# Whole attention on f32 queries and keys, each head on its own 32 rows of TensorE's array

## The chip, the cores and the metric

The kernel runs on one core of a Trainium2 chip. The metric is the time of one execution in microseconds (us), the median of several runs. A profiled execution gives a trace: for each engine every instruction with its start, its duration and what it waited for. The engines are TensorE (PE; its weight loads are listed apart as PEld), VectorE (DVE), ScalarE (ACT), GpSimd (POOL) and SyncE (SP), which issues most transfers.

## The reference

Two images of 32 x 32 tokens with 512 channels go through two layers. Layer 0 is window attention and an MLP; layer 1 is attention over all tokens of an image and then a mixture of experts. The change concerns the whole attention, cut here to what matters:

```python
qkv = xn @ w_qkv                          # 1024 tokens an image, 16 heads of 32
q = concat([q[:, :, :1], rope(q[:, :, 1:])], axis=2)      # keys the same
dots = einsum('bhqd,bhkd->bhqk', q, k) * SCALE
attn = softmax(dots, axis=-1)
out = einsum('bhqk,bhkd->bhqd', attn, v)
t = t + out_in_token_order @ w_out
```

All inputs are f32, and the maximum of each query's scores is subtracted ahead of the exponential.

## The kernel before, in words

The program runs stages one after another, each with its own tiles and semaphores (the letter ahead of a tile's name is the stage): window projections (a), window attention (b), the token stage (c), whole attention (d), then the end of layer 1 and the experts (e to h). The change touches c and d, and the helper functions that b and d shared.

**The token stage** is `proj_mlp_qkv`. It takes 4 chunks of 512 tokens in a loop of three and an unrolled last one. For each chunk TensorE does the MLP, the transposes, then for u = 0 to 7 (`QK`: four units of queries, four of keys) four f32 products into `psM` (L1388), and one product with the permutation matrix `perm` into `psR` (L1394), which rotates the unit before, and after that the values, four tiles of four products (L1399). ScalarE copies a unit out of `psM` (L1230, L1232), GpSimd multiplies the copy by the cosines (L1166), VectorE multiplies the rotated unit by the sines (L1295) and adds (L1298). The sum is then split into three bf16 pieces whose sum it is: `high` on ScalarE (L1207) and three operations on VectorE (L1300, L1302, L1304). The pieces go to DRAM, to `q1` and `k1`. ScalarE's instructions stand in one queue: the copy of unit u, then `high` of unit u-1, and after `high` of the last unit the copies of the values (L1240), which free `psM` for TensorE's next value product. On VectorE `normal2` of the next chunk stands behind unit 4.

**Whole attention** is `attention` with `G` = `Whole`. A step takes two heads of one image, 16 steps in all, four to a loop body (`SLOTS`), the last body unrolled. A head's queries and keys are two stacks of 128 rows, A and B, which hold the bf16 pieces of 32 rows each, so that A plus B sum the products of the pieces; rows 96 to 127 of stack B hold ones on the key side and, on the query side, the negated maxima of the queries as a sum of bf16 parts. The function `load` issues 14 transfers of pieces and one of values for each step, three steps ahead.

A step has 16 iterations (`F`): two groups of 512 queries by 8 blocks of 128 keys. In an iteration TensorE does, for both heads, `scores` (two bf16 products a head, A and B, into `psS`), then `weigh` of the iteration before: four f32 products of 32 columns each (`tile_position` 0, 32, 64, 96), the values of both heads and ones for the sums, into one bank `psO`. Between these stand the maxima products of the next step's two heads (`max_fill`, L744), 32 a step spread over 12 iterations by `share`: one bf16 product of stack A into one of two banks of `psM`, whose maximum over 512 keys VectorE takes (L945). At two iterations `turn` transposes the maxima (L755), and ScalarE's `place` copies them into stack B. ScalarE takes the exponential of each 128 x 512 block of scores (L859) and after each group `take` copies values and sums out of `psO` (L875, L876); VectorE inverts the sums (L977, in four parts of 128 columns), GpSimd multiplies (L915), SP stores. SP also clears a piece of `xbuf` in each step.

The queues are written out by hand: each engine's order is that of its function, and a wait at the head of an instruction holds all behind it on that engine. The first step's maxima have no step before them to lie beside: all 32 come before the first scores.

## Time and profile before

| what | value |
|---|---|
| runs | 3947.05 us median of 3 (3944.39 to 3948.41) |
| profiled execution | 3944.55 us, span of its instructions 3942.7 us |
| TensorE | busy 3472.0 us (88%), mean granted clock 0.936 |
| VectorE, ScalarE, GpSimd | busy 1275.2, 999.3 and 420.9 us |
| whole attention | first transfer issued at 1528.22, last copy out of the accumulator at 2210.59 |
| token stage | its last value product ends at 1525.1 |

Times in the rows are microseconds from the span's start. An operation is named by its source line, its engine, what it writes and reads, and its shape. A matmul's shape is rows*columns of the array and then partitions x elements of what streams through it; an f32 product of 512 columns has two records, one for each pass. A duration of a matmul runs to the end of its writing, so the distance of two starts tells what it costs the engine.

### The profile page before, as it was taken

To read this page: it belongs to the slowest core of one execution; us is meant where nothing else is said; L and a number is where in the kernel's file an instruction comes from. 1 tells how busy PE (TensorE), PEld (TensorE's weight loads), DVE (VectorE), ACT (ScalarE), POOL (GpSimd) and SP (SyncE) were. 2 spreads that over 40 slices of the span, in tenths; PEclk is the share of its full clock that TensorE was granted. 3 is DMA by queue.
4 is the path that set the end of the run, shared out by engine and by line. 5 is a ranking of instruction groups with operands and counts; after the bars stand their busy time and mean duration, and the time that the engine had idled before them with its cause. 6 is when DMAs were issued, how large, how long until landed. Compare 5 with 4: busy or idle time off the path is not lost. (4 is left out here: it accounts for less than half of the span.)

```text
span 3942.7 us, 47664 instructions
## 1 busy us (share of the span) xinstructions
PE 3472.0 (88%) x16448; PEld 1595.2 (40%) x16449; DVE 1275.2 (32%) x2245; ACT 999.3 (25%) x2002; POOL 420.9 (11%) x433
## 2 busy tenths in 40 slices
PE   6893999799989997999999799996899989998990
PEld 3452777544444442222222254443344434333440
DVE  4544666404040406767767240000000001000004
ACT  2221555312020201555555211110111111111110
POOL 1100111202020101000000013430000000000006
PEclk8996889799999997999999889998999999999995
DMA  4229777402020105223231501104846473767527
GB/s 140 112 99 213 171 163 166 173 19 80 0 80 11 48 11 128 76 76 110 78 88 58 194 0 51 56 26 160 309 154 231 154 275 126 270 240 267 212 87 259
DMA packets 261738, 509.54 MB, mean 129 GB/s; under 512 B 66360, under 2 KB 79464, under 8 KB 261581
## 3 DMA queue, kind: packets, MB, share of 16 engines
q1 hardware_dynamic: 248300, 477.29, 37.6%
q0 software_dynamic: 10240, 26.67, 2.1%
q10 hardware_dynamic: 3040, 3.44, 0.3%
q8 instruction: 104, 1.70, 0.2%
q14 instruction: 54, 0.43, 0.0%
HBM read 390.13 MB, written 127.12 MB: 131 GB/s over the span
## 5 line engine op out<-in xcount | busy, mean ns | idle before, releaser
L945 DVE TENSOR_REDUCE d_raw<-d_psM 128x1 f32<-128x512 f32 x512 | 331.5, 679 | 95.1 <-PE d_psM L744 93.6
L859 ACT ACTIVATE d_p<-d_psS 128x512 f32<-128x512 f32 x512 | 288.9, 597 | 239.4 <-PE d_psS L766 236.8
L2078 DVE TENSOR_TENSOR g_h<-g_silu,g_psU 128x512 f32<-128x512 f32 x92 | 63.2, 687 | 746.9 <-PE g_psU L1919 439.4
L784 PE MATMUL d_psO<-d_p,d_v 128*32 128x512 f32 x1024 | 270.4, 604 | 7.6 <-issue 5.3
L784 PE MATMUL d_psO<-d_p,d_ones 128*32 128x512 f32 x1024 | 269.2, 605 | 0.0
L1366 PE MATMUL c_psM<-c_xnT,c_w 128*128 128x512 f32 x512 | 223.2, 598 | 3.7 <-ACT c_xnT L1200 3.7
L744 PE MATMUL d_psM<-d_kA,d_qA 128*128 128x512 bf16 x512 | 202.4, 396 | 22.6 <-DMA d_v<-v 15.3
L1375 PE MATMUL c_psA<-c_w,c_hT 128*128 128x512 f32 x512 | 220.4, 592 | 0.0
L1919 PE MATMUL g_psG<-g_wg,g_xT 128*128 128x512 f32 x480 | 219.3, 600 | 0.0
L1968 PE MATMUL g_psD<-g_wd,g_hT 128*128 128x512 f32 x480 | 217.4, 595 | 0.0
L1919 PE MATMUL g_psU<-g_wu,g_xT 128*128 128x512 f32 x480 | 215.9, 593 | 0.0
L766 PE MATMUL d_psS<-d_qA,d_kA 128*128 128x512 bf16 x512 | 197.3, 385 | 10.2 <-issue 5.3
L766 PE MATMUL d_psS<-d_qB,d_kB 128*128 128x512 bf16 x512 | 195.9, 383 | 0.0
L2141 POOL DMA_INDIRECT h_rows<-out_e,slot x64 | 67.3, 1051 | 1184.9 <-PEq L2123 1165.7
L2031 ACT ACTIVATE g_silu<-g_psG 128x512 f32<-128x512 f32 x92 | 54.9, 597 | 515.2 <-PE g_psG L1919 413.0
L1312 DVE TENSOR_TENSOR c_x<-c_psA,c_x 128x512 f32<-128x512 f32 x16 | 11.1, 691 | 473.1 <-PE c_psA L1375 473.1
L766 PE MATMUL b_psS<-b_qA,b_kA 128*98 128x56 bf16 (+2 forms) x576 | 131.4, 249 | 27.1 <-ACT b_qC L848 11.5
L977 DVE RECIPROCAL d_sums<-d_sums 64x128 f32<-64x128 f32 x128 | 113.6, 917 | 123.4 <-ACT d_sums L876 123.4
L1366 PEld LDWEIGHTS c_psM<-c_xnT,c_w 128*128 128x128 f32 x512 | 97.9, 192 | 126.8 <-issue 125.7
L950 DVE TENSOR_REDUCE b_negmax<-b_psM 98x2 f32<-98x392 f32 (+2 forms) x224 | 114.5, 518 | 104.4 <-PE b_psM L744 101.4
L1375 PEld LDWEIGHTS c_psA<-c_w,c_hT 128*128 128x128 f32 x512 | 97.4, 190 | 122.4 <-issue 122.4
L977 DVE RECIPROCAL b_sums<-b_sums 64x196 f32<-64x196 f32 (+1 forms) x144 | 120.3, 844 | 60.4 <-ACT b_sums L876 60.4
(251 smaller groups left out, 5345.3 us busy)
## 6 DMA issues: line engine op xcount, KB each, us to landing
g_wg<-L_ffn_wg SPq DMA_DIRECT2D x32, 2048.0 KB, 12.5
g_wu<-L_ffn_wu SPq DMA_DIRECT2D x32, 2048.0 KB, 11.2
g_wd<-L_ffn_wd SPq DMA_DIRECT2D x32, 2048.0 KB, 9.6
xbuf<-d_zeros SPq DMA_DIRECT2D x16, 1280.0 KB, 6.0
g_x<-xbuf SPq DMA_DIRECT2D x33, 512.0 KB, 10.1
out_e<-g_y SPq DMA_DIRECT2D x32, 512.0 KB, 10.0
b_kA<-k SPq DMA_DIRECT2D x64, 220.5 KB
k<-a_pieces SPq DMA_DIRECT2D x8, 1323.0 KB, 4.8
```

The lines of the kernel that those rows point to most:

```text
L744: mm = pe.matmul(psM[i % 2][0:rows, j * n:(j + 1) * n], Q[p][a][x][:, q], K[p][a][x][:, k], start=(x == G.first[0]), stop=(x == G.first[-1]))
L766: mm = pe.matmul(psS[a][buf][0:G.key_rows, j * nq:(j + 1) * nq], K[p][a][x][:, G.keys(kb)], Q[p][a][x][:, G.queries(g)], start=(x == "A"), ...
L784: mm = pe.matmul(psO[at * HD:(at + 1) * HD, 0:nq], w, probs[a][buf][0:G.key_rows, j * nq:(j + 1) * nq], start=(f == 0 and j == 0), stop=(l ...
L859: act.activation(probs[a][buf][0:G.key_rows, 0:n], psS[a][buf][0:G.key_rows, 0:n], ACT.Exp).then_inc(exp_done[a], 1)
L945: dve.tensor_reduce(raw[a][:, f:f + 1], psM[i % 2][:], AX.X, ALU.max).then_inc(max_taken, 1)
L950: dve.tensor_reduce(negmax[a][0:rows, c:c + m], psM[i % 2][0:rows, 0:m * KEYS].rearrange("p (m k) -> p m k", m=m), AX.X, ALU.max, negate=T ...
L977: done = dve.reciprocal(by, by)
L1366: mm = pe.matmul(psM[m % 2][:], W1[:, c, m * P:(m + 1) * P], xnT[:, c, :], start=(c == 0), stop=(c == DC - 1))
L1375: mm = pe.matmul(psA[k % 2][:], hT[:, m, k * P:(k + 1) * P], W2[:, m, :], start=(m == 0), stop=(m == MC - 1))
L1919: mm = pe.matmul(ps[(p + u) % 2][:], xT[p][:, d, at:at + P], W[p][:, d, hf * HALF:(hf + 1) * HALF], start=(d == 0), stop=(d == DC - 1))
L1968: mm = pe.matmul(psD[:], hT[(p + u) % 2][:, i, :], WD[p][:, hf * MC + i, :], start=(hf == 0 and i == 0), stop=(hf == 1 and i == MC - 1))
L2141: pool.indirect_dma_start(got[k % AHEAD][j][:], None, scr["out_e"], bass.IndirectOffsetOnAxis(slot[:, i:i + 1], 0)).then_inc(gathered[k % ...
```

## The change

Window attention keeps the shared function, now `window_attention`, with the branches for `Whole` taken out; its instructions stay. Whole attention has its own function, `whole_attention`. It reads queries and keys as f32. A step's two heads lie on 64 partitions, slots 0 and 2 on the lower half of a tile and 1 and 3 on the upper, so each head has 32 rows of the array and the next step's two heads have the other 64 rows. Scores are one f32 product of 32 rows; the negated maxima are added by a bf16 product with ones on the same rows, ahead of it into the same bank. Each iteration does, in this order: the two products of negated maxima, a maxima product of the next step's first head, the two score products, a maxima product of the next step's second head, and the weighting of the iteration before. The maxima of the first 512 queries are transposed at iteration 11 of the step before and those of the others at iteration 3 of their own step; at the very start, after 16 of the 32 products. Values and sums of the two query groups go to the two halves of 128 partitions, inverted in eight parts of 64 columns in the next step, multiplied by GpSimd once a step and stored in two transfers. The token stage no longer splits into pieces: it stores the rotated sum as f32, and VectorE waits ahead of the multiplication by the sines for the store of the unit before last.

```diff
-                q_rows["B"], k_rows["B"] = [(q3, 0), (q3, 1), (q3, 2)], [0, 0, 1]
...
+    SLOTS, HEADS_PER_STEP, GROUPS_Q, KT = 4, 2, TOK // BANK, TOK // P
+    STEPS = IMAGES * HEADS // HEADS_PER_STEP
+    BODIES = STEPS // SLOTS
+    PAIRS = HEADS // HEADS_PER_STEP
+    ROWS = HEADS_PER_STEP * HD
+    F = GROUPS_Q * KT
+    QC = BANK // P
+    MAXES = KT * GROUPS_Q * HEADS_PER_STEP
+    PARTS = 8
+    TURN_FIRST, TURN_SECOND = 11, 3
...
+        Q, K = ([sb(f"{n}{i}", [P, TOK]) for i in range(SLOTS // 2)] for n in "qk")
+        maxQ = [sb(f"maxQ{i}", [P, TOK], BF16) for i in range(SLOTS // 2)]
...
+        raw = sb("raw", [P, GROUPS_Q, HEADS_PER_STEP, QC, 2])
+        negmax = [sb(f"negmax{g}", [P, HEADS_PER_STEP, QC]) for g in range(GROUPS_Q)]
+        maxT = [sb(f"maxT{g}", [P, QC, HEADS_PER_STEP, HD], BF16) for g in range(GROUPS_Q)]
...
+        psS = [[ctx.enter_context(nc.psum_tensor(f"d_psS{a}{i}", [P, BANK], F32)) for i in range(2)] for a in range(2)]
+        psM = [ctx.enter_context(nc.psum_tensor(f"d_psM{i}", [P, BANK], F32)) for i in range(2)]
+        psO = ctx.enter_context(nc.psum_tensor("d_psO", [P, BANK], F32))
+        psT = ctx.enter_context(nc.psum_tensor("d_psT", [ROWS, TOK], BF16))
...
+                    sp.dma_start(Q[p // 2][half, :], scr["q1"][cols, :]).then_inc(loaded[p], 16)
+                    sp.dma_start(K[p // 2][half, :], scr["k1"][cols, :]).then_inc(loaded[p], 16)
+                    sp.dma_start(V[p][:], scr["v1"][b].rearrange("(c k) d -> k c d", k=P)[:, :, bass.ds(j * ROWS, ROWS)]
+                                 ).then_inc(loaded[p], 16)
...
+                def max_fill(s, p, n):
+                    f, a = divmod(n, HEADS_PER_STEP)
+                    c, h = divmod(f, 2)
+                    r = rows(p, a)
+                    pe.wait_ge(max_taken, s * MAXES + n + 1)
+                    pe.matmul(psM[a][:], Q[p // 2][r, c * P:(c + 1) * P], K[p // 2][r, h * BANK:(h + 1) * BANK],
+                              start=True, stop=True, tile_position=(r.start, 0)).then_inc(max_full, 1)
+                def turn(s, g):
+                    pe.wait_ge(max_ready, s * GROUPS_Q + g + 1)
+                    pe.wait_ge(max_placed, s * GROUPS_Q + g + 1)
+                    pe.sem_inc(carried, 1)
+                    for c in range(QC):
+                        mm = pe.transpose(psT[:, g * BANK + c * P:g * BANK + (c + 1) * P],
+                                          maxT[g][:, c, :, :].rearrange("p a r -> p (a r)"), identb[:])
+                    mm.then_inc(max_turned, 1)
+                def minus_max(s, p, i, a):
+                    g, r = i // KT, rows(p, a)
+                    pe.wait_ge(exp_done[a], s * F + i + 1)
+                    pe.matmul(psS[a][i % 2][:], ones_b[r, :], maxQ[p // 2][r, g * BANK:(g + 1) * BANK],
+                              start=True, stop=False, tile_position=(r.start, 0))
+                def scores(p, i, a):
+                    g, kt = divmod(i, KT)
+                    r = rows(p, a)
+                    pe.matmul(psS[a][i % 2][:], K[p // 2][r, kt * P:(kt + 1) * P], Q[p // 2][r, g * BANK:(g + 1) * BANK],
+                              start=False, stop=True, tile_position=(r.start, 0)).then_inc(s_full[a], 1)
+                def weigh(s, p, i):
+                    g, kt = divmod(i, KT)
+                    for a in range(2):
+                        pe.wait_ge(exp_done[a], s * F + i + 3)
+                    if kt == 0:
+                        pe.wait_ge(o_taken, s * GROUPS_Q + g + 1)
+                    for at in range(4):
+                        a = at % 2
+                        w = V[p][:, kt, a * HD:(a + 1) * HD] if at < 2 else ones[:]
+                        mm = pe.matmul(psO[at * HD:(at + 1) * HD, :], w, probs[a][i % 2][:], start=(kt == 0), stop=(kt == KT - 1),
+                                       tile_position=(0, at * HD))
+                    mm.then_inc(o_full if kt == KT - 1 else av_done, 1)
+                def step(s, p, nxt):
+                    for i in range(F):
+                        if nxt is not None and i == 0:
+                            pe.wait_ge(loaded[nxt], loads_of[nxt])
+                        if i % KT == 0:
+                            pe.wait_ge(max_placed, s * GROUPS_Q + i // KT + 2)
+                        minus_max(s, p, i, 0)
+                        minus_max(s, p, i, 1)
+                        if nxt is not None:
+                            max_fill(s + 1, nxt, 2 * i)
+                        scores(p, i, 0)
+                        scores(p, i, 1)
+                        if nxt is not None:
+                            max_fill(s + 1, nxt, 2 * i + 1)
+                        if i:
+                            weigh(s, p, i - 1)
+                        if i == TURN_SECOND:
+                            turn(s, 1)
+                        if nxt is not None and i == TURN_FIRST:
+                            turn(s + 1, 0)
+                    weigh(s, p, F - 1)
...
+                for n in range(MAXES // 2):
+                    max_fill(0, 0, n)
...
+                turn(0, 0)
+                for n in range(MAXES // 2, MAXES):
+                    max_fill(0, 0, n)
...
+                def place(s, p, g):
+                    half = slice(p % 2 * ROWS, (p % 2 + 1) * ROWS)
+                    act.wait_ge(max_turned, s * GROUPS_Q + g + 3)
+                    act.copy(maxQ[p // 2][half, g * BANK:(g + 1) * BANK], psT[:, g * BANK:(g + 1) * BANK]).then_inc(max_placed, 1)
...
+                def take(s, p, g):
+                    half = slice(g * ROWS, (g + 1) * ROWS)
+                    act.wait_ge(o_full, s * GROUPS_Q + g + 1 + GROUPS_Q)
+                    if g == 0:
+                        act.wait_ge(o_ready, s + 1)
+                    act.copy(weighed[p % 2][half, :], psO[0:ROWS, :])
+                    act.copy(sums[p % 2][half, :], psO[ROWS:2 * ROWS, :]).then_inc(o_taken, 1)
+                def step(s, p, nxt):
+                    for i in range(F):
+                        for a in range(2):
+                            act.wait_ge(s_full[a], s * F + i + 1)
+                            used(s, i, a)
+                            act.activation(probs[a][i % 2][:], psS[a][i % 2][:], ACT.Exp).then_inc(exp_done[a], 1)
+                        if i == KT:
+                            take(s, p, 0)
+                        if i == TURN_SECOND:
+                            place(s, p, 1)
+                        if nxt is not None and i == TURN_FIRST:
+                            place(s + 1, nxt, 0)
+                    take(s, p, 1)
...
+                def reduce(s, n):
+                    f, a = divmod(n, HEADS_PER_STEP)
+                    c, h = divmod(f, 2)
+                    g, c = divmod(c, QC)
+                    dve.wait_ge(max_full, s * MAXES + n + 1)
+                    dve.tensor_reduce(raw[:, g, a, c, h:h + 1], psM[a][:], AX.X, ALU.max).then_inc(max_taken, 1)
+                def split(s, g):
+                    base = 2 * (s * GROUPS_Q + g)
+                    dve.wait_ge(max_taken, s * MAXES + (g + 1) * (MAXES // 2) + 2)
+                    dve.tensor_reduce(negmax[g][:], raw[:, g], AX.X, ALU.max, negate=True).then_inc(raw_step, 1)
+                    dve.wait_ge(raw_step, base + 1)
+                    dve.wait_ge(max_turned, s * GROUPS_Q + g + 1)
+                    high = maxT[g][:, :, :, 0].rearrange("p c a -> p a c")
+                    dve.tensor_copy(high, negmax[g][:]).then_inc(raw_step, 1)
+                    dve.wait_ge(raw_step, base + 2)
+                    dve.tensor_tensor(maxT[g][:, :, :, 1].rearrange("p c a -> p a c"), negmax[g][:], high, ALU.subtract).then_inc(max_ready, 1)
+                def invert(s, p, part):
+                    n = BANK // PARTS
+                    by = sums[p % 2][:, part * n:(part + 1) * n]
+                    dve.wait_ge(o_taken, (s + 1) * GROUPS_Q + 1)
+                    done = dve.reciprocal(by, by)
+                    if part == PARTS - 1:
+                        done.then_inc(inv_ready, 1)
+                def step(s, p, nxt):
+                    for i in range(F):
+                        if nxt is not None:
+                            reduce(s + 1, 2 * i)
+                            reduce(s + 1, 2 * i + 1)
+                            if i % KT == KT - 1:
+                                split(s + 1, i // KT)
+                        if 1 <= i <= PARTS:
+                            invert(s - 1, (p - 1) % SLOTS, i - 1)
...
-                        sp.wait_ge(split_step, ck * (3 * QK) + 3 * u + 3)
-                        dst = scr["q1" if u < QK // 2 else "k1"][:, bass.ds(b * D + u % (QK // 2) * P, P), cols]
-                        sp.dma_start(dst.rearrange("s p n -> p s n"), pieces[u % 2][:]).then_inc(p_stored[u % 2], 16)
+                        sp.wait_ge(sum_ready, ck * QK + u + 2)
+                        sp.dma_start(scr["q1" if u < QK // 2 else "k1"][bass.ds(b * D + u % (QK // 2) * P, P), cols],
+                                     turned[u % 2]).then_inc(p_stored[u % 2], 16)
...
-                def high(ck, u):
-                    act.wait_ge(sum_ready, ck * QK + u + 2)
-                    act.wait_ge(p_stored[u % 2], ck * (16 * QK // 2) + 16 * (u // 2) + 16)
-                    place = 0 if u < QK // 2 else K_PLACE[0]
-                    act.copy(pieces[u % 2][:, place, :], turned[u % 2]).then_inc(high_ready, 1)
...
-                        if u:
-                            high(ck, u - 1)
-                    high(ck, QK - 1)
...
-                    s, r = turned[u % 2], rest
-                    place = (0, 1, 2) if u < QK // 2 else K_PLACE
-                    high, mid, low = (pieces[u % 2][:, place[j], :] for j in range(3))
-                    base = ck * (3 * QK) + 3 * u
+                    s = turned[u % 2]
                     dve.wait_ge(r_full, ck * QK + u + 1)
+                    dve.wait_ge(p_stored[u % 2], ck * (16 * QK // 2) + 16 * (u // 2) + 16)
                     dve.tensor_tensor(s, psR[u % 2][:], sin[:], ALU.mult).then_inc(r_taken, 1)
                     dve.wait_ge(r_taken, ck * QK + u + 3)
                     dve.wait_ge(cos_done, ck * QK + u + 2)
                     dve.tensor_tensor(s, s, by_cos[u % 2], ALU.add).then_inc(sum_ready, 1)
-                    dve.wait_ge(high_ready, ck * QK + u + 1)
-                    dve.tensor_tensor(r, s, high, ALU.subtract).then_inc(split_step, 1)
-                    dve.wait_ge(split_step, base + 1)
-                    dve.tensor_copy(mid, r).then_inc(split_step, 1)
-                    dve.wait_ge(split_step, base + 2)
-                    dve.tensor_tensor(low, r, mid, ALU.subtract).then_inc(split_step, 1)
...
-    attention(nc, t, scr, Whole, spent)
+    whole_attention(nc, t, scr, spent)
...
```

## Rows read from the trace of the kernel before

**Rows 1.** The page, costliest groups: count | busy us, mean ns | idle before, releaser.
```profile
L945 DVE TENSOR_REDUCE d_raw<-d_psM 128x1 f32<-128x512 f32 x512 | 331.5, 679 | 95.1 <-PE d_psM L744 93.6
L859 ACT ACTIVATE d_p<-d_psS 128x512 f32<-128x512 f32 x512 | 288.9, 597 | 239.4 <-PE d_psS L766 236.8
L977 DVE RECIPROCAL d_sums<-d_sums 64x128 f32<-64x128 f32 x128 | 113.6, 917 | 123.4 <-ACT d_sums L876 123.4
L1366 PEld LDWEIGHTS c_psM<-c_xnT,c_w 128*128 128x128 f32 x512 | 97.9, 192 | 126.8 <-issue 125.7
```
**Rows 2.** Windows: busy us (instructions) of PE, PEld, DVE, ACT, POOL; clock; DMA.
```profile
1540.00:1565.00 25.00, 20.11 (x40) 4.00 (x40) 21.63 (x38) 1.00 (x1) 0.00 (x0) 0.50 1.11 236
...
1600.00:1640.00 40.00, 39.04 (x244) 11.68 (x240) 28.19 (x47) 22.18 (x39) 2.52 (x2) 1.00 0.31 94
```
**Rows 3.** Timeline of TensorE, one iteration: start us, us, instruction [idle before].
```profile
1801.39 0.38 PE L744 MATMUL d_psM<-d_kA,d_qA 128*128 128x512 bf16 x1
1801.70 0.62 PE L784 MATMUL d_psO<-d_p,d_v 128*32 128x512 f32 x2
1801.71 0.62 PE L784 MATMUL d_psO<-d_p,d_ones 128*32 128x512 f32 x2
1802.15 0.60 PE L784 MATMUL d_psO<-d_p,d_v 128*32 128x512 f32 x2
...
1802.70 0.39 PE L744 MATMUL d_psM<-d_kA,d_qA 128*128 128x512 bf16 x1
1802.93 0.38 PE L766 MATMUL d_psS<-d_qA,d_kA 128*128 128x512 bf16 x1
1803.14 0.38 PE L766 MATMUL d_psS<-d_qB,d_kB 128*128 128x512 bf16 x1
```
**Rows 4.** Timeline of TensorE where transposes stand ahead of a weighting.
```profile
1727.83 0.62 PE L784 MATMUL d_psO<-d_p,d_ones 128*32 128x512 f32 x2
1727.88 0.22 PE L755 MATMUL d_psT<-d_ident,d_maxT 128*32 128x128 bf16 x1
```
**Rows 5.** Timeline of ScalarE: copies out of the accumulator, a step apart.
```profile
1794.51 0.58 ACT L875 COPY d_weighed<-d_psO 64x512 f32<-64x512 f32 x1 [0.72 <-PE d_psO L784]
...
1834.64 0.58 ACT L875 COPY d_weighed<-d_psO 64x512 f32<-64x512 f32 x1 [0.72 <-PE d_psO L784]
...
2177.59 0.58 ACT L875 COPY d_weighed<-d_psO 64x512 f32<-64x512 f32 x1
...
2210.01 0.58 ACT L875 COPY d_weighed<-d_psO 64x512 f32<-64x512 f32 x1 [1.27 <-PE d_psO L784]
```
**Rows 6.** Timeline of SP and TensorE at the start of whole attention.
```profile
1528.22 0.35 SPq L692 DMA_DIRECT2D d_ident<-const_ident_bf  x1
...
1535.21 0.43 SPq L684 DMA_DIRECT2D d_v<-v  x1
...
1540.38 1.03 PE L744 MATMUL d_psM<-d_kA,d_qA 128*128 128x512 bf16 x2 [15.28 <-DMA d_v<-v]
...
1567.26 0.61 PE L766 MATMUL d_psS<-d_qA,d_kA 128*128 128x512 bf16 x1 [1.17 <-ACT d_qB L848]
```
**Rows 7.** Timeline of TensorE, rotations, values, transposes of chunks one, three, four.
```profile
948.00 1.02 PE L1394 MATMUL c_psR<-c_hT,c_perm 128*128 128x512 f32 x2
...
971.18 1.04 PE L1355 MATMUL c_psT<-c_ident,c_z 128*128 128x128 f32 x8
...
1324.90 1.02 PE L1394 MATMUL c_psR<-c_hT,c_perm 128*128 128x512 f32 x2
...
1340.17 9.81 PE L1399 MATMUL c_psM<-c_w_qkv,c_zT 128*128 128x512 f32 x16 [5.15 <-ACT c_hT L1240]
1349.82 1.04 PE L1355 MATMUL c_psT<-c_ident,c_z 128*128 128x128 f32 x8
...
1509.39 1.98 PE L1394 MATMUL c_psR<-c_hT,c_perm 128*128 128x512 f32 x4
1511.21 13.90 PE L1399 MATMUL c_psM<-c_w_qkv,c_zT 128*128 128x512 f32 x32
```

More of the change, by code:

```diff
@@ L543, in raster, with window_attention @@
             out.rearrange("p (r c) -> p r c", c=SIDE)[:, y:y + r, x:x + c]
[L546 to L584 removed]
+def window_attention(nc, t, scr, G):
     V = G.name
@@ L607, in share @@
         lots = 2 * F1
-        start = 2 if whole else 0
-        fills = F - 2 - start
-        a, b = (-(-lots * max(0, min(x - start, fills)) // fills) for x in (f, f + 1))
+        fills = F - 2
+        a, b = (-(-lots * min(x, fills) // fills) for x in (f, f + 1))
         return range(a, b)
@@ L752, in turn @@
                     for c in range(NQ):
-                        q = slice(c * P, (c + 1) * P) if whole else G.max_part(c)[0]
+                        q = G.max_part(c)[0]
                         rows = q.stop - q.start
```

239 lines of the change are left out of this document (155 added, 84 removed).

## The prediction

> **What bounds the kernel now.** Start with the page's busy tenths: TensorE is at 8 or 9 in nearly every slice, so the question in each stage is what TensorE does there and where it stops. The diff touches two stages, the token stage (letter c) and whole attention (letter d). The windows answer places the bound of attention: in 40 us of its steady part TensorE is busy 39.04 us at granted clock 1.00, VectorE 28.19, ScalarE 22.18 [rows 2]. So a step costs what TensorE's instructions cost, and ScalarE's copies out of the accumulator, one step apart, give its length: 1834.64 - 1794.51 = 40.13 us; the last step, which has no next heads to take maxima of, has 2210.01 - 2177.59 = 32.42 [rows 5]. The timeline of one iteration [rows 3] shows the price list. A bf16 product of 512 columns takes 0.21 to 0.22 us from start to start. The four f32 products of the weighting, each on 32 columns of the array, run side by side: all four first passes start at 1801.70 and 1801.71, their second passes at 1802.15, 0.45 later. From the start of the last bf16 product to the first one behind the weighting pass 1.31 us; less its own 0.22 that is 1.09 for a weighting with the change of tile shape on both sides. In the token stage the timeline shows TensorE standing 5.15 us for ScalarE [rows 7].
>
> **The change part by part.** *Scores and maxima.* Before, a step has 64 bf16 score products and 32 bf16 maxima products on all rows. After, each of its 16 iterations has two bf16 products of the negated maxima, two f32 score products and two f32 maxima products, six in all, on four row groups of 32 rows: the two heads at hand on two groups (0.23 bf16 and then two f32 passes each), the two next heads on the others (two passes each). A lone f32 pass of 512 columns takes 0.43 (32 of them in 13.90 us from 1511.21 on) [rows 7]. The trace before has no two products on different row groups at once. Bounds for the block of six: side by side, 0.23 + 0.45 + 0.43 = 1.11, the longest group; one behind the other, 2 x 0.22 + 8 x 0.43 = 3.88. I take 1.11, since the nearest row, four column tiles, shows four f32 products in 0.88 where one alone takes 0.86 [rows 3]. With the 1.09 of the weighting an iteration is 2.20, and 16 are 35.2. I price the change between row tiles and column tiles like that between full array and column tiles; that too no row shows, and 0.1 more in each would be 0.2 an iteration, 51 us in all 256.
>
> *Around the block.* VectorE's maximum of one product is 0.679 [rows 1], 1.36 an iteration, plus eight reciprocals a step on 64 columns instead of 128: between half of 0.917 and all of it [rows 1]; I take half, 0.46, because the columns halve. 1.82 is still under 2.20, but the second maxima product waits for the bank that the second maximum frees, about 0.25 into the next block, and everything behind it in TensorE's queue, the weighting first, waits with it: 0.03 an iteration, 0.5 a step (1.3 if the reciprocals do not shrink, 12 us in all). Four transposes, twice a step, in a third tile shape: 0.3 each, 0.6. Three stalls get worse because iterations get shorter. Behind the eighth weighting ScalarE does two exponentials (0.597 each, rows 1) and then two copies of 0.58 [rows 5] before the accumulator is free; they end about 3.7 after that iteration's start and TensorE would be there at 3.4: 0.4. The last weighting waits for its own exponentials: 0.5. At the head of a step an iteration without weighting brings the maxima products closer together than VectorE's maxima: 0.5. The three small operations that turn maxima into bf16 pairs add 0.3. Sum of a step: 35.2 + 0.5 + 0.6 + 1.7 = 38.0, against 40.1: 2.1 less, in 15 steps **-31.5**. Gaps at the loop's back edge I leave as they are. In the last step the products of next heads are gone but the block is not shorter: 35.2, 0.3 for its one set of transposes and 1.3 of stalls are 36.8 against 32.4, **+4.4**.
>
> *Start of attention.* Before, the first head pair has 15 loads, issued from 1528.22 on, the last at 1535.21, and the first product runs at 1540.38 [rows 6]. After, it has three, issued by about 1530; with the same 5.2 us from the value load's issue to the first product the first product runs at 1535.4: **-5.0**. The eight memsets on VectorE that lay beside the loads go too, so nothing else is late. Then come 32 maxima products before any score: 26.9 us before (1540.38 to 1567.26), set by VectorE at 0.69 each, while the granted clock stays at 0.50, the 1.2 GHz level, with TensorE busy 20.1 of 25 us by the profile's count [rows 2]. An f32 product there has two passes of 0.86. With two banks the chain is product, maximum, product: 2 x 0.86 + 0.21 until it is written + 0.69 + 0.1 for two signals = 2.7 for a pair of heads, 16 times, plus 1.4 for the split and the transposes now put in the middle: 44.6, **+17.7**. At full clock the pair would be 0.86 + 0.16 + 0.69 + 0.1 = 1.8 and the whole 30.3, +3.4. I take the slow one, since what stood there before did not raise the clock.
>
> *Token stage.* The six operations that split each rotated query or key into three bf16 pieces go (one on ScalarE, three on VectorE, with their semaphores). In three of four chunks ScalarE's copy of a value tile stands behind such a piece, which waits for VectorE, and TensorE waits for the copy: 5.15 us at 1340.17, after which 16 passes take 9.81 instead of half of 13.90, because the clock fell during the wait [rows 7]. From the second-last rotation product to the next transposes such a chunk takes 1349.82 - 1324.90 = 24.9, the first chunk 971.18 - 948.00 = 23.2; the last chunk, which does not stall, runs 1.82 to its first value product and 32 passes of 0.43 behind, 15.5. The gain is 9.4 and 7.7; with the mean for the chunk between, **-25.6**. What hides the rest: per unit VectorE keeps two operations of 0.69 where TensorE needs 4.3. The wait added in front of VectorE's multiplication, that the store of the unit before last has landed, is released in some 5 us (as the value load, rows 6) where it has 8.6; if not, the rotation's bank is late and TensorE with it. If ScalarE's copies stay late for another reason, this whole term is lost.
>
> *At no cost.* SP's loads go from 15 to 3 a step and the output store from one to two, three steps ahead of use; POOL's two products of 64 rows become one of 128 rows behind the reciprocals, where SP's store waits for it and nobody else until the end.
>
> Sum against the profiled execution: 3944.55 - 25.6 - 5.0 + 17.7 - 31.5 + 4.4 = 3904.6; the median of the runs shown is 2.5 above that execution, so **3907**.
>
> **The rivals.**
>
> *Weights are not loaded under a product of the same rows (slower).* An f32 load of 128 columns takes 0.192 [rows 1]. If it has to wait until the product before it has left its row group, the group is 0.23 + 2 x (0.19 + 0.43) = 1.47, 0.36 more an iteration, 92 in 256: 3999. It decides from 0.15 an iteration on, where 39 us of gain are gone. Against it: in the token stage f32 passes follow each other on the same rows every 0.43 with a 0.19 load for each, so the load is hidden. For it: no row shows this in a 32-row tile. The Trainium skill (TensorE: Matmul & The Clock Gate, Part 3: Packing small matmuls, What overlaps and what doesn't) states that a load overlaps running products only when the row group differs. By that rule the time is this rival's; the token stage's passes disagree with it.
>
> *Products start strictly in program order (slower).* Then the second pass of a maxima product, stuck behind its first, holds up the scores: passes start at 0, 0.45, 0.88, 1.31 and 1.74 and the block ends at 2.17, 1.06 more; in 240 iterations 254, and 7 in the last step: 4168. Against it: in [rows 4] weightings, which the program issues behind the eight transposes, start at 1727.83, before the last transpose at 1727.88, so tiles of different columns overtake each other. The same section of the skill states that products start and end in program order; this case's rows contradict it for column tiles, and for row tiles they say nothing.
>
> *A little of everything.* Tile changes or starts cost 0.05 to 0.25 an iteration more than priced: 3920 to 3971. The new pair of shapes, never seen here, speaks for it.
>
> *The clock rises in the opening maxima.* 14 less: 3893. For it: products of two heads now run at once there. Against it: 25 us of these maxima stayed at 0.50 [rows 2].
>
> That VectorE or ScalarE becomes the bound is out: a step asks 32 x 0.68 + 8 x 0.46 + 1.2 = 27 of VectorE, 32 x 0.6 + 6 x 0.58 = 23 of ScalarE.
>
> **How the numbers follow.** Forecast with the slow opening 0.38, with the fast one 0.20, a little of everything 0.15, unhidden loads 0.15, program order 0.12. A change under 0.2% (8 us) can't be told from none. Below 3939 lie the first two and a third of the next: faster 0.62; between, 0.06; slower 0.32. The likeliest case alone has 3880 to 3925 (0.05 an iteration either way, and the fast opening). The range that holds 8 in 10 leaves out program order and some edges: 3868 (fast opening and the block 0.1 shorter) to 4030 (unhidden loads and 0.1 more an iteration).
>
> **What would show it.** In the timeline of an iteration the six products start within some 20 ns on four groups and the weighting begins 1.2 us later; a step is 38 us by the accumulator copies, the last 37. In the opening the clock row reads 0.50 and it lasts 45 us. In the token stage no value product waits for ScalarE and no slow passes follow. Second passes that start only when another group's have ended show program order; gaps of 0.2 between a group's passes show unhidden loads. Steps at 40 us or more make the prediction wrong.

## The result: 0.63% faster, less than forecast

The changed kernel takes 3920.1 us (median of 4 runs, 3916.4 to 3927.4), the kernel before, in the same comparison, 3945.8. The ratio is 0.9937, with a 95% interval of 0.9922 to 0.9953. The forecast was 3907, its likeliest case 3880 to 3925. The profiled execution took 3916.87 us against 3944.55 before, 27.7 less; the stages below are compared between these two.

The page of the changed kernel, busy times and costliest groups (count, busy us, mean ns, idle before and its releaser):

```profile
PE 3467.5 (89%) x17344; PEld 1602.1 (41%) x17345; DVE 1159.6 (30%) x2148; ACT 954.5 (24%) x1970; POOL 403.1 (10%) x417
...
L1206 DVE TENSOR_REDUCE d_raw<-d_psM 128x1 f32<-128x512 f32 x512 | 329.9, 686 | 238.5 <-PE d_psM L1034 238.5
...
L1151 ACT ACTIVATE d_p<-d_psS 128x512 f32<-128x512 f32 x512 | 277.8, 595 | 250.6 <-PE d_psS L1058 249.5
...
L1034 PEld LDWEIGHTS d_psM<-d_k,d_q 32*128 32x128 f32 x1024 | 129.8, 194 | 63.5 <-DVE d_raw L1206 48.6
```

VectorE's maximum and ScalarE's exponential cost what they did [rows 1]. The last line is of TensorE's weight loads for the maxima products (L1034): they sit idle 63.5 us in all, 48.6 of it ended by VectorE's maxima (L1206). That alone does not show that TensorE stands still, since a load can wait while other products run. Before, the same loads sat idle for longer (groups of us 1560 to 2212):

```profile
L744 PEld LDWEIGHTS d_psM<-d_kA,d_qA 128*128 128x128 bf16 x484 | 46.8, 97 | 164.0 <-DVE d_raw L945 139.2
```

Whether a wait for VectorE costs anything is read from single iterations, further down.

Windows of the changed kernel (busy us and instructions of PE, PEld, DVE, ACT, POOL; clock; DMA): the opening's maxima, a steady stretch, and a stretch behind each of the loop's two jumps.

```profile
1509.78:1556.33 46.55, 41.28 (x69) 15.50 (x70) 19.91 (x33) 0.58 (x1) 0.00 (x0) 0.50 0.22 37
1640.00:1680.00 40.00, 39.34 (x311) 11.93 (x314) 26.82 (x49) 21.79 (x40) 1.27 (x1) 1.00 0.21 60
1717.60:1724.40 6.80, 6.48 (x30) 1.95 (x26) 3.04 (x5) 3.45 (x5) 0.00 (x0) 0.50 0.00 1
1878.00:1884.80 6.80, 6.25 (x28) 1.95 (x26) 2.89 (x5) 3.41 (x5) 0.00 (x0) 0.50 0.00 0
```

The opening takes 46.55 us at clock 0.50, where [rows 2] and [rows 6] had 26.88. The steady part looks like that of before: TensorE all but full, clock 1.00.

ScalarE's copies out of the accumulator (timeline), the answer to [rows 5]:

```profile
1636.86 0.58 ACT L1143 COPY d_weighed<-d_psO 64x512 f32<-64x512 f32 x1 [1.27 <-PE d_psO L1071]
...
1675.34 0.58 ACT L1143 COPY d_weighed<-d_psO 64x512 f32<-64x512 f32 x1 [1.27 <-PE d_psO L1071]
...
1713.80 0.58 ACT L1143 COPY d_weighed<-d_psO 64x512 f32<-64x512 f32 x1 [1.27 <-PE d_psO L1071]
...
1757.92 0.58 ACT L1143 COPY d_weighed<-d_psO 64x512 f32<-64x512 f32 x1 [1.27 <-PE d_psO L1071]
...
2148.37 0.58 ACT L1143 COPY d_weighed<-d_psO 64x512 f32<-64x512 f32 x1 [1.27 <-PE d_psO L1071]
...
2184.26 0.58 ACT L1143 COPY d_weighed<-d_psO 64x512 f32<-64x512 f32 x1 [1.27 <-PE d_psO L1071]
```

A step is 1675.34 - 1636.86 = 38.48 us (before 40.13, forecast 38.0), the last one 35.89 (before 32.42). The step that holds the loop's jump is 1757.92 - 1713.80 = 44.12, 5.6 above its neighbours; the other such step is 44.63. Before, these two were 44.13 and 43.36.

Two iterations on TensorE (timeline), the answer to [rows 3]:

```profile
1742.58 0.39 PE L1051 MATMUL d_psS<-d_maxQ,d_ones_b 32*128 32x512 bf16 x2
1742.58 0.71 PE L1034 MATMUL d_psM<-d_k,d_q 32*128 32x512 f32 x2
1742.81 0.59 PE L1058 MATMUL d_psS<-d_q,d_k 32*128 32x512 f32 x2
1743.12 0.61 PE L1034 MATMUL d_psM<-d_k,d_q 32*128 32x512 f32 x2
1743.23 0.59 PE L1058 MATMUL d_psS<-d_q,d_k 32*128 32x512 f32 x2
1743.76 0.62 PE L1071 MATMUL d_psO<-d_p,d_v 128*32 128x512 f32 x2
...
1744.75 0.39 PE L1051 MATMUL d_psS<-d_maxQ,d_ones_b 32*128 32x512 bf16 x2
1744.76 0.69 PE L1034 MATMUL d_psM<-d_k,d_q 32*128 32x512 f32 x1
1744.98 0.59 PE L1058 MATMUL d_psS<-d_q,d_k 32*128 32x512 f32 x2
1745.09 0.79 PE L1034 MATMUL d_psM<-d_k,d_q 32*128 32x512 f32 x2
1745.41 0.59 PE L1058 MATMUL d_psS<-d_q,d_k 32*128 32x512 f32 x2
1745.62 0.59 PE L1034 MATMUL d_psM<-d_k,d_q 32*128 32x512 f32 x1
1746.14 0.62 PE L1071 MATMUL d_psO<-d_p,d_v 128*32 128x512 f32 x2
```

In the first iteration the four row groups start together at 1742.58 (two products of the negated maxima, two maxima products) and the weighting follows 1.18 later. In the second, only one maxima product (x1) starts with the block; the other comes at 1745.09, 0.33 late, and the weighting 1.39 after the block's start. The iterations alternate like this, 2.17 and 2.38 us from weighting to weighting. VectorE's two maxima of the first iteration's products (timeline):

```profile
1743.74 1.29 DVE L1206 TENSOR_REDUCE d_raw<-d_psM 128x1 f32<-128x512 f32 x2 [1.23 <-PE d_psM L1034]
```

They run one after the other and end at 1745.03; the late product starts 0.06 behind.

Stage by stage (us, from the traces; the 15 steps run from the first step's first product to the copy that ends step 14):

| stage | before | after | measured | forecast |
|---|---|---|---|---|
| token stage | 768.7 | 741.1 | -27.5 | -25.6 |
| its end to the first attention product | 15.3 | 12.0 | -3.3 | -5.0 |
| opening maxima | 26.9 | 46.6 | +19.7 | +17.7 |
| 15 steps | 610.3 | 592.0 | -18.3 | -31.5 |
| last step | 32.4 | 35.9 | +3.5 | +4.4 |
| all else | | | -1.8 | 0 |

Nearly the whole difference to the forecast lies in the 15 steps. Rows two to five, the attention, add up to +1.6 where -14.4 was forecast. So the attention itself gained nothing: the kernel is faster by what the token stage saved. Three questions followed: whether the token stage gained for the reason given, what sets the opening, and what the steps lose.

### The profile page after: what moved, and what is told of

Same layout as the page of the kernel before. It is cut to its first block and busy times, and to the rows that moved or that the text cites. A ratio compares the mean times of both kernels' runs of the same rounds, so it can differ in the third digit from the quotient of the medians.

```text
span 3915.1 us, 48881 instructions
## 1 busy us (share of the span) xinstructions
PE 3467.5 (89%) x17344; PEld 1602.1 (41%) x17345; DVE 1159.6 (30%) x2148; ACT 954.5 (24%) x1970; POOL 403.1 (10%) x417
## 5 line engine op out<-in xcount | busy, mean ns | idle before, releaser
L1206 DVE TENSOR_REDUCE d_raw<-d_psM 128x1 f32<-128x512 f32 x512 | 329.9, 686 | 238.5 <-PE d_psM L1034 238.5
L1034 PE MATMUL d_psM<-d_k,d_q 32*128 32x512 f32 x1024 | 367.3, 682 | 22.2 <-DMA d_v<-v 12.0
L1151 ACT ACTIVATE d_p<-d_psS 128x512 f32<-128x512 f32 x512 | 277.8, 595 | 250.6 <-PE d_psS L1058 249.5
L1058 PE MATMUL d_psS<-d_q,d_k 32*128 32x512 f32 x1024 | 267.9, 601 | 0.0
L1034 PEld LDWEIGHTS d_psM<-d_k,d_q 32*128 32x128 f32 x1024 | 129.8, 194 | 63.5 <-DVE d_raw L1206 48.6
L2149 PEld LDWEIGHTS g_psG<-g_wg,g_xT 128*128 128x128 f32 x480 | 88.5, 190 | 126.0 <-issue 126.0
## 6 DMA issues: line engine op xcount, KB each, us to landing
g_wu<-L_ffn_wu SPq DMA_DIRECT2D x32, 2048.0 KB, 11.8
g_wd<-L_ffn_wd SPq DMA_DIRECT2D x32, 2048.0 KB, 13.6
```

Source lines behind the costliest of these rows:

```text
L1034: pe.matmul(psM[a][:], Q[p // 2][r, c * P:(c + 1) * P], K[p // 2][r, h * BANK:(h + 1) * BANK], start=True, stop=True, tile_position=(r.sta ...
L1058: pe.matmul(psS[a][i % 2][:], K[p // 2][r, kt * P:(kt + 1) * P], Q[p // 2][r, g * BANK:(g + 1) * BANK], start=False, stop=True, tile_posit ...
L1151: act.activation(probs[a][i % 2][:], psS[a][i % 2][:], ACT.Exp).then_inc(exp_done[a], 1)
L1206: dve.tensor_reduce(raw[:, g, a, c, h:h + 1], psM[a][:], AX.X, ALU.max).then_inc(max_taken, 1)
L2149: mm = pe.matmul(ps[(p + u) % 2][:], xT[p][:, d, at:at + P], W[p][:, d, hf * HALF:(hf + 1) * HALF], start=(d == 0), stop=(d == DC - 1))
```

## The experiments

**The token stage: the splitting put back, whole and in part.**

```diff
+ act.wait_ge(sum_ready, ck * QK + u + 2)              # both
+ act.copy(pieces[u % 2][:, place, :], turned[u % 2])  # both
...
+ dve.wait_ge(high_ready, ck * QK + u + 1)             # both; in the second kernel ahead of the product with the sines
+ dve.tensor_tensor(r, s, high, ALU.subtract)          # the first kernel only
+ dve.tensor_copy(mid, r)                              # the first kernel only
+ dve.tensor_tensor(low, r, mid, ALU.subtract)         # the first kernel only
```

With all of it:

> The changed kernel with the whole splitting of queries and keys put back into its token stage: the rounding to bf16 on ScalarE and the three operations on VectorE, their pieces thrown away, the f32 values stored as in the changed kernel. Theory (the 27.5 us that the token stage lost are the stall that the splitting made): the stage goes from 741.1 us back to 764 to 770, and the kernel is 23 to 29 us slower than the changed one, about 3944. Rival (the stage gained from what the change stores and moves, not from the splitting): the stage stays below 748 and the kernel within 7 us of 3917 to 3920.

With ScalarE's rounding alone:

> The changed kernel with ScalarE's rounding to bf16 alone put back, with its wait for VectorE's sum, and without the three operations of VectorE. Theory (ScalarE's queue only passed on the lateness that VectorE's three operations made): the token stage stays within 3 us of 741.1 and the kernel within 3 us of the changed one. Rival (the .62 us on ScalarE and its place in that queue are the stall themselves): the stage goes back to 760 us or more, the kernel is about 20 to 27 us slower than the changed one.

The groups of the value products within the token stage (busy us, mean ns, idle before and its releaser): the changed kernel,

```profile
L1629 PE MATMUL c_psM<-c_w_qkv,c_zT 128*128 128x512 f32 x128 | 55.6, 592 | 0.0
```

with all the splitting back,

```profile
L1651 PE MATMUL c_psM<-c_w_qkv,c_zT 128*128 128x512 f32 x128 | 62.5, 647 | 14.5 <-ACT c_hT L1489 14.5
```

and with ScalarE's part alone:

```profile
L1640 PE MATMUL c_psM<-c_w_qkv,c_zT 128*128 128x512 f32 x128 | 56.4, 594 | 0.6 <-ACT c_hT L1487 0.4
```

The whole splitting brings back 14.5 us of waiting for ScalarE, and products of 647 ns instead of 592 (another 3.3 us stand ahead of the rotation products); the stage takes 768.9 us and the kernel 3945.6 (ratio to before 0.9998, 0.9986 to 1.001). The gain of this stage is the stall that the splitting made. ScalarE's part alone gives 744.7 us and a kernel of 3920.9. The stage is 3.6 us longer, a little more than the 3 allowed, but the rival's 20 are not there. So ScalarE is only where the wait shows: it comes late when VectorE's three operations stand beside its rounding. (These three without the rounding, whose result they need, were not run.)

**The opening: more banks.**

```diff
- pe.wait_ge(max_taken, s * MAXES + n + 1)
- pe.matmul(psM[a][:], ...
+ if n >= 6: pe.wait_ge(max_taken, n - 6 + 3)          # in the opening only
+ pe.matmul([psM[0], psM[1], psS[0][0], psS[1][0], psS[0][1], psS[1][1]][n % 6][:], ...
...
```

> The changed kernel with the 32 maxima products that open the attention going through six PSUM banks instead of two. Theory A (in the opening each product waits for the maximum that frees its bank, two banks deep, and TensorE stands at half clock): at half clock the products alone bound it, 16 pairs of 1.72 us, so the opening goes from 46.6 us to 27 to 30 us and the kernel gains 16 to 19 us, about 3900. Theory B (the denser products also bring the clock back to 2.4 GHz): VectorE's 32 maxima of .69 us bound it, 22 to 25 us, and the kernel gains 21 to 25 us, about 3895. Rival (the rows of the heads, not the banks, keep the products apart): no change, 46 us and 3917 to 3920.

The window of its opening:

```profile
1512.88:1543.18 30.30, 28.55 (x68) 10.92 (x68) 21.40 (x37) 0.58 (x1) 0.00 (x0) 0.50 0.29 52
```

The opening falls to 30.3 us with TensorE busy 28.55 of them, and the clock stays at 0.50. That is theory A: the two banks held the products apart. The attention as a whole is 17.1 us shorter. The kernel takes 3910.0 (ratio 0.9916, 0.9900 to 0.9933), not about 3900: in its profile the other stages, which run the same code, are 5 us longer.

**The opening: products ahead of it.**

```diff
+ for n in range(6):
+     pe.matmul(psO[0:HD, :], ones[:], zeros[:], start=True, stop=True, tile_position=(0, 0))
  pe.wait_ge(loaded[0], 48)
```

> The changed kernel with six f32 products of constants set ahead of the wait for the first loads of the attention, where TensorE stands idle for 12.0 us. Theory (the opening is at half clock because of that pause, and would keep 2.4 GHz if entered with it): the opening goes from 46.6 to about 31 us, the kernel gains about 15 us. Rival (the clock falls in the opening by its own sparse products, whatever comes ahead): the opening stays at 44 to 47 us and the kernel within 3 us of 3917 to 3920.

Two windows of it, the opening with 0.9 us behind it, and the 6.7 us around its beginning:

```profile
1508.99:1555.00 46.01, 41.80 (x71) 14.89 (x70) 21.18 (x35) 0.58 (x1) 0.00 (x0) 0.53 0.20 35
1505.30:1512.00 6.70, 5.92 (x16) 1.65 (x15) 1.29 (x2) 0.00 (x0) 0.00 (x0) 1.00 1.13 209
```

The added products did raise the clock, to 1.00 from 1505.2 on, but it fell again at 1512.0, three us into the opening, and stayed at 0.50. The opening still takes 45.1 us (1508.99 to 1554.12) and the kernel 3916.5 (0.9927, 0.9911 to 0.9944). So the rival holds: a high clock at its start does not last through the opening's own products.

**The opening: the idle rows kept busy.**

```diff
+ for k, bank in ((2, psO), (3, psS[1][1])):      # after each pair of maxima products
+     pe.matmul(bank[:], zeros[k * HD:(k + 1) * HD, 0:P], zeros[k * HD:(k + 1) * HD, :],
+               start=True, stop=True, tile_position=(k * HD, 0))
...
```

> The maxima products of the opening through five PSUM banks, and beside each pair of them two f32 products of zeros on the 64 rows that stand idle in the opening (rows 64 to 127), into other banks. Theory (the opening stays at half clock, even when its products are dense as in the kernel with six banks, because only two of the four groups of rows work): the clock is 1.00 in the opening after its first microseconds, VectorE's maxima bound it, 22 to 26 us against 30.3, and the kernel gains 4 to 8 us on the one with six banks, about 3900 to 3903. Rival (the added products change nothing in the clock, or they hold back the maxima products): opening at 30 us or longer, kernel 3905 to 3915.

A window of its opening:

```profile
1516.00:1536.00 20.00, 17.39 (x126) 8.54 (x121) 19.30 (x37) 0.58 (x1) 0.00 (x0) 1.00 0.26 46
```

With products on all four row groups the clock reads 1.00 from 1516.0 to 1536.5. VectorE is busy 19.30 of 20 us, so it is now the bound, and the opening takes 22.9 us (1512.79 to the first product of a step at 1535.66). The kernel takes 3893.3 us (0.9862, 0.9844 to 0.9880), less than the 3900 to 3903 expected. From the first product to the end of the first step it takes 24.5 us less than the changed kernel; with six banks and no products of zeros that was 17.2.

**The steps: shorter maxima.**

```diff
- dve.tensor_reduce(raw[...], psM[a][:], AX.X, ALU.max)
+ dve.tensor_reduce(raw[...], psM[a][:, 0:BANK // 2], AX.X, ALU.max)
```

> The changed kernel with each maximum taken over 256 of the 512 keys in its bank; the other half of each maximum is left out, all products stay. Theory (in a step every other block of six products is some .2 us longer, since the second maxima product waits there for VectorE's two maxima of .69 us one after the other): with shorter maxima every iteration takes 2.17 us as the short ones do, a step goes from 38.3 to 36.6 to 37.0 us, the 15 steps give 20 to 25 us and the opening another 3 to 8; the kernel is 23 to 33 us faster than the changed one, about 3890. Rival (the long iterations are TensorE's own, by the order of the passes in the row groups): steps stay at 38.3, only the opening gains, 3912 to 3917.

One iteration of it on TensorE (timeline):

```profile
1783.35 0.39 PE L1051 MATMUL d_psS<-d_maxQ,d_ones_b 32*128 32x512 bf16 x2
1783.35 0.71 PE L1034 MATMUL d_psM<-d_k,d_q 32*128 32x512 f32 x2
...
1785.52 0.39 PE L1051 MATMUL d_psS<-d_maxQ,d_ones_b 32*128 32x512 bf16 x2
1785.53 0.71 PE L1034 MATMUL d_psM<-d_k,d_q 32*128 32x512 f32 x2
```

Both maxima products (x2) now start with every block, the regular iterations are all 2.17 us, and a step is 36.91 us by the copies, against 38.48. Kernel: 3891.3 us (0.9865, 0.9847 to 0.9883). The long iterations are VectorE's doing. Not all of the 1.6 us a step is theirs: a step of the changed kernel has six of them, 0.2 each, and its head shrinks too, where the first weighting comes 3.56 us after the first block's start, and 3.03 with shorter maxima.

**The steps: the second bank freed by ScalarE.**

```diff
+ act.wait_ge(max_full, (s + 1) * MAXES + 2 * i + 2)
+ act.copy(aside[i % 2][:], psM[1][:]).then_inc(copied, 1)     # ahead of the two exponentials
...
+ pe.wait_ge(copied, (s - 1) * F + n // 2 + 1)                 # the second bank's product waits for the copy
...
- dve.tensor_reduce(raw[...], psM[a][:], AX.X, ALU.max)
+ dve.tensor_reduce(raw[...], (psM[0] if a == 0 else aside[n // 2 % 2])[:], AX.X, ALU.max)
```

> The changed kernel with the second maxima bank of each iteration copied by ScalarE into SBUF, ahead of its two exponentials, so that the bank comes free after one copy of .58 us and not after two maxima of .69; VectorE takes that maximum from the copy; nothing is left out. Theory (a block waits every other time for the second bank): the bank is free 1.75 us after the block starts, iterations are 2.17 us, a step 36.7 to 37.5 us against 38.3 to 38.5, the kernel 13 to 25 us faster than the changed one, 3895 to 3905. Rival (ScalarE becomes late: per iteration 1.76 of 2.17 us, and the six copies of .58 us that a step has besides push the exponentials behind the products that need them): steps at 38.3 or longer, kernel 0 to 20 us slower than the changed one.

The group of the weighting's products, us 1760 to 2140: this kernel,

```profile
L1076 PE MATMUL d_psO<-d_p,d_v 128*32 128x512 f32 x634 | 167.7, 606 | 15.2 <-ACT d_p L1164 8.4 <-ACT d_sums L1155 6.7
```

and the changed one:

```profile
L1071 PE MATMUL d_psO<-d_p,d_v 128*32 128x512 f32 x624 | 165.1, 606 | 1.6
```

Both theories hold in part. The regular iterations are 2.17 us, as with shorter maxima. But a step is 37.87 us, 0.6 under the changed kernel and above the 36.7 to 37.5 expected, because around ScalarE's copies out of the accumulator the weighting now waits for it: 15.2 us of idle time in this stretch instead of 1.6. The attention is 6.5 us shorter; the kernel takes 3916.9 us (0.9928, 0.9913 to 0.9944), which can't be told from the changed one and misses the 3895 to 3905 expected.

**The row groups: maxima products on the rows of the heads at hand.**

```diff
- max_fill(s + 1, nxt, 2 * i)
+ max_fill(s + 1, nxt, 2 * i, p)      # rows and data of heads p, not nxt; 2 * i + 1 the same
```

> The changed kernel with each maxima product of a step put on the 32 rows of the head at hand (and on its data, so the maxima of the next two heads are left out, those of the heads at hand are taken again), in the place of the rows of the next two heads; the number, order and waits of the products stay. Theory (the block of six products takes 1.1 us because four groups of rows work side by side): two groups then hold .23 + 4 x .43 us each, a block is about 1.95 us, an iteration .75 to .95 us longer, the 15 steps together 180 to 230 us longer, the kernel about 4100 to 4150. Rival (a product of few rows is short whatever group it is on, and the array takes products of one group side by side as well): within 10 us of 3917 to 3920.

One iteration on TensorE (timeline):

```profile
2201.16 0.39 PE L1052 MATMUL d_psS<-d_maxQ,d_ones_b 32*128 32x512 bf16 x2
2201.39 0.59 PE L1035 MATMUL d_psM<-d_k,d_q 32*128 32x512 f32 x1
2201.40 0.69 PE L1059 MATMUL d_psS<-d_q,d_k 32*128 32x512 f32 x1
2201.82 0.59 PE L1035 MATMUL d_psM<-d_k,d_q 32*128 32x512 f32 x1
...
2203.31 0.62 PE L1072 MATMUL d_psO<-d_p,d_v 128*32 128x512 f32 x2
```

On one row group the passes follow each other: 0.23 behind the bf16 product, then 0.43 apart. The weighting starts 2.15 after the block, where it is 1.18 with four groups. An iteration is 3.14 us, a step 51.0, 12.5 more, 188 in 15 steps as expected. The kernel is still slower than expected: 4218 us (1.0703, 1.0672 to 1.0735), since the clock stood at 0.50 for long stretches. A window of the second to the fourth step, and one from behind the first jump on:

```profile
1655.00:1800.00 145.00, 144.52 (x848) 58.11 (x848) 76.67 (x130) 59.19 (x108) 3.79 (x3) 1.00 0.17 50
1807.80:1903.40 95.60, 95.60 (x297) 33.12 (x296) 26.89 (x46) 21.59 (x39) 1.26 (x1) 0.50 0.09 25
```

Behind the jump TensorE is busy throughout, on two row groups in the blocks, at half clock for 96 us. With four groups the same stretch lasted 6.8 us. The clock also stayed at 0.50 from the opening until 1650.8, through the whole first step (97.1 us, against 42.1), and for 20 us behind the second jump. These three stretches make up the other 91 of the 279 us between the two profiled executions. In between, the same products ran at 1.00, as the first window shows: in the steps two groups kept the high clock once they had it. What brought it back after 96 us in one place and after 20 in another is open.

**The jumps: loops written out.**

```diff
- with pe.Fori(0, BODIES - 1) as it:      # and the same on the other four engines
+ for it in range(BODIES - 1):
```

> The changed kernel with the loops of the whole attention written out on all five engines, so that nothing jumps back between its 16 steps. Theory (the jump costs TensorE some 3 us of pause and, by the fallen clock after it, as much again): the two long steps of 44.1 and 44.6 us become 38.3 to 38.5 as the others, the kernel is 9 to 13 us faster than the changed one, about 3907. Rival (what is paid there is the fetching of instructions, which straight code has to do too): pauses stay, at these or other places, and the kernel is within 4 us of 3917 to 3920 or slower.

TensorE's first product behind a jump in the changed kernel (timeline, idle time in brackets),

```profile
1716.67 0.39 PE L1051 MATMUL d_psS<-d_maxQ,d_ones_b 32*128 32x512 bf16 x2 [2.92 <-issue]
```

and ScalarE's copies at the same place with the loops written out:

```profile
1673.67 0.58 ACT L1143 COPY d_weighed<-d_psO 64x512 f32<-64x512 f32 x1 [1.27 <-PE d_psO L1071]
...
1711.99 0.58 ACT L1143 COPY d_weighed<-d_psO 64x512 f32<-64x512 f32 x1 [1.27 <-PE d_psO L1071]
...
1750.32 0.58 ACT L1143 COPY d_weighed<-d_psO 64x512 f32<-64x512 f32 x1 [1.27 <-PE d_psO L1071]
```

All steps are 38.3 us, the two long ones too, and the clock stays at 1.00 from 1562.7 to 2173.7. The attention is 13.6 us shorter, the kernel takes 3897.3 us (0.9877, 0.9859 to 0.9895). One thing more goes with the loops: in the changed kernel ScalarE loads a table, 1.28 us, ahead of the first exponential of each loop body. TensorE is not seen to wait for it there: behind the first jump the exponentials end at 1720.64, and the weighting, which stands behind a half-clock pass of 1720.51, follows at 1721.49. The whole gain is more than the stage explains: in the profiled executions 7 us of the rest lie in the experts' stage, which runs the same code and lies between 1143 and 1156 us in the profiles of this study. Why it does is open, and it means that a few us between two kernels of this study need not come from the attention.

**Together.** The opening of five banks with the idle rows busy, and the loops written out:

> The opening of five banks with products of zeros on the idle rows, and the loops of the whole attention written out, together. If the two gains are of different stretches, as the traces of each alone say, they add: 24.5 us in the opening and 13.7 us from the jumps and the steps, 38 us off the changed kernel, 3879 to 3885. Rival (the clock that the opening keeps up is paid for later, by a fall in another place): less than 30 us, 3890 or more.

It takes 3884.0 us (0.9854, 0.9839 to 0.9869). The attention is 38.9 us shorter than in the changed kernel, so the gains add; the kernel as a whole is 36 us faster. With ScalarE's copy of the second bank as well:

> The same, and the second maxima bank copied by ScalarE as well. If the copy shortens the steps by .8 to 1.7 us, another 12 to 25 us: 3855 to 3872. If ScalarE becomes late by it, 3880 or more.

It takes 3877.1 us (0.9834, 0.9821 to 0.9847), the least of all kernels tried; the copy is worth 6.4 us of attention here, half of the least expected.

## Why the prediction held in sign and missed in size

The sign came from the token stage: the attention's four terms, -14.4 together in the forecast, came to +1.6. Only the 15 steps missed by more than 2 us.

*Token stage, -25.6 against -27.5.* Right in cause and nearly in size, shown by the splitting put back.

*Start of attention, -5.0 against -3.3.* The value load is issued at 1502.50 and the first product runs at 1509.78, 7.3 us later; I carried over 5.2 from [rows 6]. The step that failed is that the load lands as fast as before; in the other runs of this code it took 5.5 to 7.6.

*Opening, +17.7 against +19.7.* Mechanism and clock as forecast: half clock, and a chain of product, maximum, product over two banks, which six banks removed. What was mis-sized is the pair of heads, 2.7 forecast and 2.85 measured (1509.78 to 1512.63, the starts of the first two pairs). The rival with the clock risen is out. I took the slow clock because it stood there before; that in the opening products on two row groups stay at 0.50 even when they are packed, I did not foresee.

*15 steps, -31.5 against -18.3.* Here the forecast failed, in three terms of its sum that make the missing 13 us: 12 plain steps, two with a jump, and the first. The 12 plain steps took 38.44 on average, not 38.0, which is 5. The two steps with a jump took 44.1 and 44.6, 11.8 above two plain ones of 38.47; before, theirs was 7.2 above. The line "Gaps at the loop's back edge I leave as they are" set this difference, 4.6 us, at nothing; with the plain steps' miss in them the two are 5.5 over. The pause itself grew little, from 2.83 to 2.92 us at the first jump and from 2.50 to 3.29 at the second. These rows show it in the kernel before (timeline, first product behind each jump and the first weighting that follows):

```profile
1731.78 0.61 PE L766 MATMUL d_psS<-d_qA,d_kA 128*128 128x512 bf16 x1 [2.83 <-issue]
...
1735.53 0.62 PE L784 MATMUL d_psO<-d_p,d_v 128*32 128x512 f32 x2 [0.41 <-ACT d_p L859]
...
1895.96 0.39 PE L766 MATMUL d_psS<-d_qA,d_kA 128*128 128x512 bf16 x1 [2.50 <-issue]
...
1899.29 0.62 PE L784 MATMUL d_psO<-d_p,d_v 128*32 128x512 f32 x2 [1.42 <-ACT d_p L859]
```

What grew most is the price of the clock's fall behind it: 6.8 us at half clock behind each jump now, 3.4 behind the first and none behind the second before. If all of such a stretch is TensorE's, half of it is lost, 6.8 against 1.7. With the 0.9 of the pauses that makes 6.0. Against it stand the 1.8 that the weightings behind the jumps waited for ScalarE before (0.41 and 1.42, with the table load of 1.28 ahead of the exponentials), which are gone: 4.2 by this estimate, where 4.6 was found. And the first step, which I took to gain 2.1 like the rest, was 0.6 longer (42.1 against 41.5), 2.7 over: the clock came back 7.7 us into it (1564.0) instead of 3.6 (1570.9).

*A step inside.* The block and the weighting were priced at 2.20 and took 2.17: 0.5 a step less than forecast. What was mis-sized most is the wait for the second bank, 0.5 forecast and 1.2 measured, six long iterations of 0.2. I had seen it coming, but let a lateness of 0.25 lengthen the block by 0.03. In fact the product comes 0.33 late, its own first pass takes 0.53 (1745.09 to 1745.62), not 0.45, and the block ends 0.21 later, in every other iteration. (The first passes of the maxima products take as long in the short iterations, 1742.58 to 1743.12.) The rest, transposes and stalls, was forecast at 2.3 and is 2.6 (38.48, less 16 x 2.17 and 1.2); the stall at the step's head, forecast at 0.5, is part of it. The reciprocals, taken at 0.46, are 0.54, within the bounds given.

*Last step, +4.4 against +3.5.* Right in kind: with the maxima products gone the block is not shorter.

*Rivals.* Loads are hidden under passes of the same row group: the scores' first passes start at 1742.81, their second at 1743.23, 0.42 apart, and the load between them, 0.19 long, starts at 1742.81 too, under the first pass. The Trainium skill (TensorE: Matmul & The Clock Gate, Part 3: Packing small matmuls, What overlaps and what doesn't) states that a load overlaps running products only when the row group differs; the trace disagrees, and the measurement decides. Program order is out too: the scores' first passes (1742.81) start before the second passes of the maxima product ahead of them in the program (1743.12). The same section of the Trainium skill states that products start and end in program order; here different row groups overtake each other. "A little of everything" fits the time, 3920, but not the cause: its extra 0.05 to 0.25 for tile changes is not there.

## What to carry to other kernels

A wait that only comes late every other iteration is still a term of the sum: take the second of two banks that are filled together and emptied one after the other, compare the moment it is free with the next fill, and follow the lateness through the whole block. When products become narrower in rows, look again at every stretch where the clock may fall, since a pause of the same length can cost more behind it. Where the wait shows up (ScalarE's copy in the token stage) need not be where it is made: put the suspects back one at a time.

## What the runs showed of the hardware that was not expected

A busy TensorE did not always have the high clock. In the opening, products on two row groups, packed to 28.55 of 30.3 us, ran at 0.50 throughout; with products of zeros on the other two groups the clock stood at 1.00 for 20 us of the same opening. In the kernel that puts six products on two groups, half clock held for 96 us behind a jump with TensorE busy all the time, where four groups were back at 1.00 after 6.8 us. But between such stretches the same two groups ran at 1.00 for 145 us: there, what the idle rows delayed was the clock's return. Products that do nothing were worth their place, 7.3 us up to the end of the first step.
